# Lead-in of an attention kernel: another order of the query, key and value products

### Which function is being tuned?

```python
x = x + xattn(layernorm(x), ctx, ctx, Wq, Wk, Wv, Wo, bo)
# 16 heads of 16 columns
q, k, v = proj(xq, Wq), proj(xk, Wk), proj(xv, Wv)
dot  = 1/sqrt(16) * einsum('bmhf,bnhf->bhmn', q, k)
out  = einsum('bhmn,bnhf->bmhf', softmax(dot), v)     # then Wo and bo
...
x = x + attn(layernorm(x), W1, b1, W2, b2)          # masked, no softmax
x = x + ffn(layernorm(x), wg, w1, w2)               # 8 experts, top 1
```

### Which lines change?

`pe_fast` turns `x` ahead of the first key products and puts the two halves of the queries between the terms of group 0's keys. The first maximum is made in two halves, with two clears ahead of the first and four between them, and both stand ahead of the keys of group 1; the shift's transpose stands between the two halves of those keys. The values of group 0 move behind its first scores, group 1's values and group 2's keys one place on. The query weights are loaded in two halves, and the context of group 1 is asked for once `wk` has landed. The first ones rows go from GpSimd to VectorE, `wv_lo` the other way, and the orders of ScalarE, VectorE and GpSimd follow.

```diff
--- before.py
+++ after.py
@@ -224,7 +224,7 @@
         ROW_DMAS = 8
         CLEARED = 6
         NDMA = NSLOT * QUADS
-        WARM = 5
+        WARM = 3
 
         def keys(n):
 
@@ -306,7 +306,10 @@
         def sp_fast(sp):
             issue_ctx(sp, fast, 0)
             sp.wait_ge(pro("x"), 16)
-            sp.dma_start(wq_sb[:, :, :], wq).then_inc(pro("wq"), 16)
+            for half in range(2):
+                cols = slice(half * NSLOT * D // 2, (half + 1) * NSLOT * D // 2)
+                sp.dma_start(wq_sb[:, :, cols], wq[:, :, cols]).then_inc(pro(f"wq{half}"), 16)
+            sp.wait_ge(pro("wk"), 16)
             issue_ctx(sp, fast, 1)
             sp.dma_start(wv_f, wv).then_inc(pro("wv"), 16)
             issue_ctx(sp, fast, 2)
@@ -332,13 +335,17 @@
                 nc.gpsimd.tensor_copy(kst[0][0:PR, KT * j:KT * j + KT, 0:CH],
                                       k_hi[0][PR * j:PR * j + PR, :, 0:CH].bitcast(F32)).then_inc(pro("slot0"), 1)
 
-        def pool_more_ones(pool):
-
-            pool.wait_ge(pro("q_st_a"), 2)
-            nc.gpsimd.memset(kst[1][ONE_ROWS, :, :].bitcast(F32), 1.0).then_inc(pro("more_ones"), 1)
-            pool.wait_ge(pro("more_ones"), 1)
-            nc.gpsimd.memset(kst[0][ONE_ROWS, :, CH:WIDE].bitcast(F32), 1.0).then_inc(pro("more_ones"), 1)
-            pool.wait_ge(pro("more_ones"), 2)
+        def pool_ones(pool, b, pairs, cols):
+
+            nc.gpsimd.memset(kst[b][ONE_ROWS, pairs, cols].bitcast(F32), 1.0).then_inc(pro("ones"), 1)
+
+        def pool_value_weights(pool):
+
+            pool.wait_ge(pro("slot0"), QUADS)
+            pool.wait_ge(pro("wv_hi"), 1)
+            nc.gpsimd.tensor_tensor(wv_lo[:, :, :], wv_f, wv_hi[:, :, :].bitcast(F32), ALU.subtract)\
+              .then_inc(pro("wv_lo"), 1)
+            pool.wait_ge(pro("wv_lo"), 1)
 
         def key_terms(b, m, n_keys, terms):
 
@@ -391,17 +398,17 @@
             for m in range(KT):
                 for e in range(KT):
                     part(wk_hi, ctx_hi, e, m, e == 0, False)
+            pe_queries(pe, 0)
             pe.wait_ge(pro("w_lo"), 1)
             for m in range(KT):
                 for e in range(KT):
                     part(wk_lo, ctx_hi, e, m, False, False)
-            pe.wait_ge(pro("consts"), 16)
-            pe_turn(pe, pro)
             pe.wait_ge(fast("ctx_lo"), 1)
             for m in range(KT):
                 for e in range(KT):
                     mm = part(wk_hi, ctx_lo, e, m, False, e == KT - 1)
                 mm.then_inc(fast("keys"), 1)
+            pe_queries(pe, 1)
 
         def pe_keys(pe, n, m, terms):
             if terms[0] == 0:
@@ -426,9 +433,9 @@
             if i == 0:
                 pe.wait_ge(fast(f"stack{n % 2}"), stacked(n))
             if g == 0:
-                pe.wait_ge(pro("ones"), 1)
-            if n in (1, 2) and i == 0:
-                pe.wait_ge(pro("more_ones"), n)
+                pe.wait_ge(pro("ones0"), 1)
+            if n == 1 and i == 0:
+                pe.wait_ge(pro("ones"), 3)
             if g < 2:
                 pe.wait_ge(fast("shift"), g + 1)
             else:
@@ -442,30 +449,28 @@
                 pe.wait_ge(fast("v_out"), pairs_before(n) + i // 4 + 1)
             weigh_half(weights[g % WRING], n % 2, i // 2, i % 2).then_inc(fast("weighted"), 1)
 
-        def pe_queries(pe):
+        def pe_queries(pe, half):
 
             pe.wait_ge(pro("xn_t"), 1)
-            pe.wait_ge(pro("wq"), 16)
-            for j in range(NPAIR):
+            pe.wait_ge(pro(f"wq{half}"), 16)
+            for j in range(half * NPAIR // 2, (half + 1) * NPAIR // 2):
                 for e in range(KT):
                     for slot in range(NSLOT):
                         col = (j * NSLOT + slot) * PR
                         mm = nc.tensor.matmul(s_ps[1][slot * PR:(slot + 1) * PR, j * T:(j + 1) * T],
                                               wq_sb[:, e, col:col + PR], xn_t[:, e, :],
                                               start=(e == 0), stop=(e == KT - 1))
-                if j % (NPAIR // 2) == NPAIR // 2 - 1:
-                    mm.then_inc(pro("q_ps"), 1)
-
-        def pe_first_max(pe):
-
-            pe.wait_ge(pro("q_st_a"), 2)
-            pe.wait_ge(pro("q_st_b"), 2)
-            pe.wait_ge(pro("slot0"), QUADS)
-            for h in range(H):
+            mm.then_inc(pro("q_ps"), 1)
+
+        def pe_first_max(pe, half):
+
+            pe.wait_ge(pro("q_st_a"), half + 1)
+            pe.wait_ge(pro("q_st_b"), half + 1)
+            pe.wait_ge(pro("slot0"), (half + 1) * QUADS // 2)
+            for h in range(half * HH, (half + 1) * HH):
                 mm = nc.tensor.matmul(s_ps[0][:, h * MAXK:(h + 1) * MAXK], q_st[0:PR, h // 2, h % 2, :],
                                       kst[0][0:PR, h // 2, 0:MAXK], start=True, stop=True)
-                if h % HH == HH - 1:
-                    mm.then_inc(fast("heads_scores"), 1)
+            mm.then_inc(fast("heads_scores"), 1)
 
         def pe_shift(pe, s, parts):
 
@@ -480,24 +485,33 @@
         def pe_fast(pe):
             for _ in range(2 * WARM):
                 clear_acc()
+            pe.wait_ge(pro("consts"), 16)
+            pe_turn(pe, pro)
+            clear_acc()
+            clear_acc()
             pe_first_keys(pe)
-            pe_queries(pe)
-            for m in range(KT):
-                pe_keys(pe, 1, m, range(6))
-            pe_first_max(pe)
-            pe.wait_ge(pro("wv_hi"), 1)
-            pe.wait_ge(pro("w_lo"), 2)
-            pe_values(pe, 0, 0)
+            for _ in range(2):
+                clear_acc()
+            pe_first_max(pe, 0)
+            for _ in range(4):
+                clear_acc()
+            pe_first_max(pe, 1)
+            pe_keys(pe, 1, 0, range(6))
             pe_shift(pe, fast, 2)
-            pe_values(pe, 0, 1)
+            pe_keys(pe, 1, 1, range(6))
             done = 0
             for g, (n, i) in enumerate(PLACES):
                 pe_scores(pe, n, i)
-                if n == 0 and i < 2:
-                    for t in (2 * i, 2 * i + 1):
+                if n == 0 and i == 0:
+                    pe.wait_ge(pro("wv_lo"), 1)
+                    for t in range(2):
+                        pe_values(pe, 0, t)
+                if n == 0 and i in (1, 2):
+                    for t in (2 * i - 2, 2 * i - 1):
                         pe_values(pe, 1, t)
-                if n == 0 and i >= 2:
-                    pe_keys(pe, 2, i - 2, range(6))
+                if n == 0 and i == 3:
+                    for m in range(KT):
+                        pe_keys(pe, 2, m, range(6))
                 late = 1 if n == GROUPS - 2 else 0
                 if n > 0 and late <= i % 4 < 2 + late and n + 1 < GROUPS:
                     pe_values(pe, n + 1, i // 4 * 2 + i % 4 - late)
@@ -571,24 +585,26 @@
             act.dma_start(c_sb[:, 0:EARLY], consts[:, 0:EARLY]).then_inc(pro("consts"), 16)
             act.wait_ge(fast("ctx_in0"), 16)
             nc.scalar.activation(ctx_hi[0][:, :, 0:CH], ctx_f[0][:, :, 0:CH], ACT.Copy).then_inc(fast("ctx_hi"), 1)
+            act_query_high(act, 0)
             for m in range(KT):
                 act_keys(act, 0, m)
-            act_query_high(act, 0)
+            act_query_pair(act, 0)
+            act_query_high(act, 1)
             act.wait_ge(fast("ctx_in1"), 32)
             nc.scalar.activation(ctx_hi[1][:, :, :], ctx_f[1][:, :, :], ACT.Copy).then_inc(fast("ctx_hi"), 1)
-            act_query_high(act, 1)
+            act_query_pair(act, 1)
             act_split_high(act, "wv", wv_f, wv_hi)
-            for half in range(2):
-                act_query_pair(act, half)
             for m in range(KT):
                 act_keys(act, 1, m)
-            act.wait_ge(fast("values"), 1)
-            nc.scalar.activation(v_st[0][:, 0:2, :, 0:HD], v_ps3.rearrange("p t (h d) -> p t h d", h=H), ACT.Copy)\
-              .then_inc(fast("v_out"), 1)
             for g, (n, i) in enumerate(PLACES):
                 act_weights(act, g)
-                if n == 0 and i >= 2:
-                    act_keys(act, 2, i - 2)
+                if g < 2:
+                    act.wait_ge(fast("values"), g + 1)
+                    nc.scalar.activation(v_st[g][:, 0:2, :, 0:HD], v_ps3.rearrange("p t (h d) -> p t h d", h=H),
+                                         ACT.Copy).then_inc(fast("v_out"), 1)
+                if n == 0 and i == 3:
+                    for m in range(KT):
+                        act_keys(act, 2, m)
                 if n > 0 and i % 4 == 3 and n + 2 < GROUPS:
                     act_keys(act, n + 2, i // 4)
 
@@ -651,29 +667,28 @@
                                            op1=ALU.subtract).then_inc(pro("q_sel"), 1)
 
         def dve_fast(dve):
+            nc.vector.memset(kst[0][ONE_ROWS, :, 0:CH].bitcast(F32), 1.0).then_inc(pro("ones0"), 1)
             dve.wait_ge(pro("x"), 16)
             dve_moments(dve, pro, x_sb)
+            dve_norm(dve, pro, x_sb)
```

(28 more changed lines are left out.)

### What did one profiled run look like?

How to read it: one execution, slowest core, us unless ns; L and a number is a source line. 1 busy time by engine, 2 the same in 40 slices (tenths; PEclk the granted TensorE clock), 3 DMA queues, 4 the chain that set the end, 5 groups by cost and what they waited for, 6 DMA issues and landing times.

```text
span 393.9 us, 11958 instructions
## 1 busy us (share of the span) xinstructions
PE 378.0 (96%) x5267; PEld 331.3 (84%) x5267; DVE 136.8 (35%) x210; ACT 231.6 (59%) x266; POOL 13.4 (3%) x25
## 2 busy tenths in 40 slices
PE   7899899999999999999999999999999999977796
PEld 4789799899999999999999999999999999735343
DVE  3654342334133413332333233323432321034422
ACT  2547487568657865776577557765875586710010
POOL 5600000000000000000000000000000000000000
PEclk9989999999999999999999999999999999989999
DMA  7677787778868868888687987875687357129800
GB/s 254 168 185 170 176 203 179 199 201 215 201 176 222 218 146 226 210 197 193 189 214 166 223 215 206 202 185 139 169 192 160 83 150 182 49 81 426 348 2 17
DMA packets 33461, 72.26 MB, mean 183 GB/s; under 512 B 6400, under 2 KB 20352, under 8 KB 32384
## 3 DMA queue, kind: packets, MB, share of 16 engines
q1 hardware_dynamic: 32976, 71.01, 68.6%
q10 hardware_dynamic: 432, 0.47, 0.3%
HBM read 33.05 MB, written 0.13 MB: 84 GB/s over the span
## 4 chain that ended last, share of the span: by engine, by line
PE 91%; DVE 3%; DMA 2%; ACT 1%; issue 1%; POOL 0%; POOLq 0%; DVEq 0%
PE s_ps L366 25%; PE acc_ps L374 22%; PE v_ps L357 18%; PE k_ps L348 17%; PE s_ps L879 2%; DMA wq_sb<-in_wq 1%; ACT weights L535 1%; PE k_ps L898 1%; PE v_ps L898 1%; PE acc_ps L842 1%; DMA x_sb<-in_x 1%; PE s_ps L453 1%; PE s_ps L465 0%; PE k_ps L717 0%; PE s_ps L829 0%
## 5 line engine op out<-in xcount | busy, mean ns | idle before, releaser
L535 ACT ACTIVATE weights<-s_ps 128x1024 f32<-128x1024 f32 x196 | 198.9, 1026 | 104.8 <-PE s_ps L366 76.7
L366 PE MATMUL s_ps<-q_st,kst 128*128 128x256 f32 x784 | 127.7, 286 | 0.0
L366 PEld LDWEIGHTS s_ps<-q_st,kst 128*128 128x128 f32 x784 | 112.5, 190 | 14.2 <-issue 6.1
L374 PE MATMUL acc_ps<-weights,v_st 128*17 128x128 f32 x3136 | 92.7, 273 | 2.3 <-issue 1.4
L374 PEld LDWEIGHTS acc_ps<-weights,v_st 128*17 128x17 f32 x3136 | 82.9, 98 | 7.8 <-issue 2.0
L610 DVE COPY v_st<-v_ps 128x512 f32<-128x512 f32 x48 | 33.2, 692 | 130.9 <-PE v_ps L357 130.9
L603 DVE TENSOR_TENSOR k_lo<-k_ps,k_hi 128x512 fp32r<-128x512 f32 (+1 forms) x50 | 33.9, 681 | 75.4 <-ACT k_hi L528 75.4
L357 PE MATMUL v_ps<-wv_hi,ctx_hi 128*128 128x256 f32 x196 | 40.2, 287 | 0.3 <-DVE v_st L610 0.3
L357 PE MATMUL v_ps<-wv_lo,ctx_hi 128*128 128x256 f32 x196 | 39.7, 285 | 0.0
L357 PE MATMUL v_ps<-wv_hi,ctx_lo 128*128 128x256 f32 x196 | 39.3, 282 | 0.0
L348 PE MATMUL k_ps<-ctx_lo,wk_hi 128*128 128x512 f32 x96 | 37.3, 395 | 0.0
(11 more groups left out here) (139 smaller groups left out, 133.1 us busy)
## 6 DMA issues: line engine op xcount, KB each, us to landing
kst<-k_hi SPq DMA_DIRECT2D x192, 128.0 KB, 2.6
ctx_f<-in_ctx_t SPq DMA_DIRECT2D x49, 256.0 KB, 4.6
kst<-k_lo SPq DMA_DIRECT2D x96, 128.0 KB, 2.4
m_sb<-in_m SPq DMA_DIRECT2D x16, 512.0 KB, 4.2
m_sb<-in_m SPq DMA_DIRECT2D x8, 1024.0 KB, 12.4
wq_sb<-in_wq SPq DMA_DIRECT2D x1, 768.0 KB, 5.4
w_sb<-in_w SPq DMA_DIRECT2D x1, 768.0 KB, 4.4
m_sb<-in_wk ACTq DMA_DIRECT2D x1, 256.0 KB, 4.2
```

The costliest lines, as they stand in the source:

```text
L366: mm = nc.tensor.matmul(dst[:, j * 2 * T:(j + 1) * 2 * T], kst[b][:, p, key0:key0 + P], q_st[:, p, :, :].rearrange("p a q -> p (a q)"), st ...
L374: mm = nc.tensor.matmul(acc_ps[PR * quad:PR * quad + VC, place * T:(place + 1) * T], v_st[b][:, t, half * HH + h, :], w[:, h * T:(h + 1) * T],
L535: nc.scalar.activation(weights[g % WRING][:, :], s_ps[g % 2][:, :], ACT.Exp).then_inc(fast("weights"), 1)
```

### What were the times without the change?

| what | us |
|---|---|
| median of 3 runs | 398.06 (396.47 to 398.29) |
| profiled execution, its own time | 395.75 |
| its span | 393.9 |
| TensorE busy (matmul) | 378.0 (96%) |
| TensorE weight loads, overlapping | 331.3 (84%) |
| ScalarE busy | 231.6 (59%) |
| VectorE busy | 136.8 (35%) |
| GpSimd busy | 13.4 (3%) |
| mean granted clock of TensorE | 0.991 |

### What was expected?

TensorE was taken to bound the kernel almost everywhere; the lead-in terms put group 1 about 1.2 us earlier, the stack gave half back, leaving about 0.6 us gain: 397.4 us, between 395.4 and 399.2.

### Faster or slower?

The edit cost 0.61% of the run time.

The changed kernel is slower: a median of 399.74 us over 20 runs (397.56 to 403.94) against 397.57 us for the kernel before (394.58 to 398.29, 20 runs). The ratio is 1.0061, 95% interval 1.0039 to 1.0083. The prediction was 397.4 us, a small gain. Every ratio here leaves out runs that took over 1.5% longer than the fastest of the same kernel, so that it is not quite the quotient of the medians.

The account below looks back on a forecast made before the run.

Parts of the forecast that it names:

- the clock would stay up, minus 1.7 us: Lead-in, behind the first maximum: clears break it up, so about 3.3 us at 1.2 GHz vanish, saving 1.7 us.
- Minus 1.3 and 0.5 us for waits: Lead-in: queries fill TensorE's wait for ctx_lo of group 1, saving 1.3 us; smaller waits save 0.5 us.
- plus 1.4 us for six clears: Lead-in: six clears added behind the keys, at 0.23 us each, cost 1.4 us.
- keys 0.9 us later: Lead-in: first key products start about 0.9 us later, as the cast of wk stands behind the turn of x.
- the stack of key copies, which had slack, would end last: SyncE's twelve copies of group 1's keys: end last, at about 29.7 us, giving back half of the gain.
- The forecast was 29.7 us: Stack for group 1: keys end near 19 us, copies issue for about 7.5 us, the last lands 2.4 us behind.
- only the moment of entry into group 1 can move the end: Whole kernel: TensorE bounds it almost everywhere, so only the start of group 1's scores, at 30.28 us, matters.

### Why was the prediction wrong?

**The main cause.** The change made the kernel 0.61% slower (interval 0.39 to 0.83%), and about half of that or a little more comes from its front: the turn of `x`, which waits for the constants, ahead of the first key products, with six clears in place of ten and half of the queries between the key terms. With only this front put into the old kernel the time rose by 0.37% (0.06 to 0.69%); with only this front taken out of the changed kernel 0.29% was left (-0.05 to 0.64%). Together that is 0.66%, against 0.61% for the whole, but the intervals are too wide to divide the loss exactly.

**What the front costs.** TensorE has done its six clears by 4.4 us, then idles 0.9 us until the constants have landed, and the turn, the first keys and the first 48 query products run slowly: 1.22 us for four key products, 2.69 us for the queries. With eight clears, which only fill that gap, they took 0.73 and 1.95 us, and the scores of group 1 started at 29.75 in place of 30.84 us. The ratio to the kernel before was then 1.0041 (1.0011 to 1.0070) in place of 1.0061 (1.0039 to 1.0083), which points the same way but is not clear of noise. The slow queries recur: in all four traces with six clears ahead of the turn these 48 products took 2.32 to 3.61 us, in all four with eight or ten clears 1.95 us. The slowness is TensorE's lower clock. The clears tell the level: one came every 0.43 us at the start, and every 0.22 us at 5.8 us in the old kernel with the new front, a factor of two, as between 1.2 and 2.4 GHz. The profile's windows print a granted clock of 1.00 for 6 to 10 us, but in the changed kernel the trace has no clock record before 9.60 us, just where three query products go from 0.21 to 0.11 us. With eight clears the records begin at 6.85 us, in the two traces of the kernel before at 5.99 and 6.81 us. The Trainium skill, "TensorE: Matmul & The Clock Gate", Part 1, says that the throttled state is the default and that activity releases it; the trace agrees, with the first clears at half pace although nothing held them up. In the old kernel with the new front the records begin early, at 4.4 us, but the clock fell again from 7.9 to 11.3 us, under the queries. Which part of the front matters besides the number of clears (the late cast of `wk`, the split loads) no run separates.

**That the clock would stay up, minus 1.7 us: this step failed.** The prediction took the half clock of 3.3 us behind the maximum in the one trace of the kernel before, and booked its removal as a gain. The stretch did leave the lead-in, but the changed kernel's trace has one at 50.6 to 54 us instead, where TensorE is busy too. Over the runs that the ratios rest on and whose clock is on record, the mean granted clock is 0.992 for both kernels (17 runs of the changed kernel, 42 of the old): the change saved nothing of it, where one such stretch less in each run would have raised the mean by about 0.004, as half of 3.4 us is 0.4% of the span. This mean leaves out the slow start, which has no record. That the late clears hold the clock in the lead-in was right: without them it fell at 17.4 us, the mean was 0.984, and the kernel took 402.87 us. What brings a stretch later, in some traces and not in others, is open.

**Minus 1.3 and 0.5 us for waits, plus 1.4 us for six clears, keys 0.9 us later: the first, third and fourth were about right, the second was not, and a term was missing.** The 1.3 us wait for `ctx_lo` is gone. The clears cost 1.5 us (0.54 and 0.97), and the first key products start 1.1 us later. The smaller waits did not shrink: 0.3 us for the query weights went, but 0.9 us for the constants came, most of the 1.1 us just named, and 0.5 us for ScalarE to empty the values, where 0.3 us had gone on VectorE. And the slow front, about 1.2 us (0.5 on the keys, 0.7 on the queries), was not in the sum at all: no term allowed for products that run slower there than in the trace of before, where ten clears had gone ahead of them. This is the second step that failed.

**That the stack of key copies, which had slack, would end last: right in kind.** The copies for group 1 start 4.2 us later than before, the last lands at 30.80 us, and the scores of group 1 start at 30.84 us. The forecast was 29.7 us, but its terms, keys that end at 19 us, 7.5 us of issues and 2.4 us to land, add up to 28.9 us. The keys ended at 20.79 us, 1.8 us later than forecast, 1.2 of it the slow front; the copies took 10.0 us from there, as against 9.9.

**That only the moment of entry into group 1 can move the end: this failed too.** Two variants entered earlier than the 30.28 us of the old kernel's first trace and were not faster than the old kernel. With eight clears in the changed kernel the entry came at 29.75 us, as forecast, and the kernel was 0.41% slower; with the old front in the changed kernel it came at 29.08 us, and 0.29% was left. Behind the entry TensorE can still stand still or run at half clock. With the old front it waited 3.0 us for the key copies of groups 2 and 3, which SyncE issues one after the other; 1.0 us of that, at group 2, no other trace shows, but the old kernel's second trace, with the entry at 30.79 us, also waited 2.3 us at group 3. So the waits do not come from an early entry alone.

**What stays open.** The 0.29% left with the old front has an interval that includes zero. The waits on those copies are seen in single traces and could be part of it, but no run took them away. The values' place is not it: with group 0's values back ahead of the first scores the ratio was 1.0092 (1.0059 to 1.0125).

### What carries over to other kernels?

Don't book a half-clock stretch of one trace as a gain of an order that avoids it: look at the mean granted clock over many runs, before and after, and at where the trace's clock records begin, as the start may have none. Work that is moved to the very start runs at the pace of a TensorE that has just begun, so count it at the durations of the first instructions; clears that filled the idle time ahead of it brought the entry 1.1 us forward here. And where a lead-in hands over to a chain of copies, an early entry is not yet a gain: see what TensorE waits for behind it.

### What was not expected of the hardware?

Two executions of the same unchanged kernel had spans of 393.9 and 398.4 us, with two and three half-clock stretches ahead of the store at the end and, in one of them, a wait of 2.3 us on a copy.

In six of the eight traces TensorE also stood still at 46 to 50 us, in the midst of products that were ready to run, with nothing in the profile that released it. In the first trace of the kernel before and in the changed kernel (us in total, times, longest):

```profile
PE acc_ps L374 <- issue: 1.4, 1, 1.4
```

```profile
PE acc_ps L381 <- issue: 1.7, 1, 1.7
```

It was 3.0 us without the late clears, and none in the second trace of the kernel before or with the old front in the changed kernel. The transfers of the traces give a hint. On queue 8 each trace has a few packets of 16 KB of the kind "instruction". In all six traces with the pause one of them ends at 46.2 to 51.2 us, and TensorE goes on 1.5 to 1.6 us after its end. In the two without, the packet came at 39.3 and 40.6 us. So the pause looks like a wait for instructions that were fetched late; that is argued from the times alone, and no run tried it.
